# Gate adjacency in pairs, features in eight groups, biases spread over the blocks

### What does this kernel compute?

```python
h = relu(layernorm(x))
x = x + (adj @ h + beta[:, None] * h) / (adj.sum(1) + beta)[:, None] @ K0 + bias0
h = relu(layernorm(x))
messages = h @ W_msg + b_msg
q = messages @ W_q
k = messages @ W_k
gates = sigmoid(q @ k.T / sqrt(128) + gate_bias) * adj * adj
u = relu(concat([h, gates @ messages], 1) @ W_upd + b_upd)
x = x + layernorm(u) * ln_gamma + ln_beta
```

### Which lines change?

The gate adjacency is loaded by ScalarE in two halves (pairs) at units 3 and 5 instead of whole at unit 3, each with a semaphore of its own, and squared in two halves at units 9 and 12 instead of whole at unit 7; the first gate product on VectorE moves from unit 9 to 10. The features come in eight groups of four chunks instead of four groups of four and two of eight, the last ones later between the adjacency tiles; the row constants are loaded later and the weights earlier. GpSimd adds three of the biases before block 1 and the other five at unit 3 of blocks 2 to 6, and does the low parts of the features in another order. In blocks without gates VectorE takes the low parts of units 2, 5, 8 and 11; as block 0 has no low parts, this is block 1 alone. ScalarE copies the degrees at unit 0 instead of 1, and waits for the row constants at its first sigmoid instead of ahead of block 0.

```diff
@@ -37,16 +37,16 @@
 NATIVE = {b: range(UNITS) if b == 0 else (14, 15) for b in range(BLOCKS)}
 
 LO_ON_VECTOR_GATED = (3, 7, 11)
-LO_ON_VECTOR = (3, 7, 11)
-
-
-GROUP_START = [0, 4, 8, 12, 16, 24]
-GROUP_SIZE = [4, 4, 4, 4, 8, 8]
-GROUPS = len(GROUP_SIZE)
-
-X_AFTER_QUAD = {0: (1, 2), 1: (3,), 2: (4,), 3: (5,)}
-ROWS_AFTER_QUAD = 1
-WEIGHTS_AFTER_QUAD = 9
+LO_ON_VECTOR = (2, 5, 8, 11)
+
+
+GROUPS = QUADS
+GROUP_START = [g * QUAD for g in range(GROUPS)]
+GROUP_SIZE = [QUAD] * GROUPS
+
+X_AFTER_QUAD = {0: (1, 2), 1: (3,), 2: (4,), 3: (5,), 4: (6,), 5: (7,)}
+ROWS_AFTER_QUAD = 6
+WEIGHTS_AFTER_QUAD = 7
 
 GATED_FROM = 2
@@ -58,7 +58,7 @@
 ACT = mybir.ActivationFunctionType
 
-X_STATS_AT = {1: 3, 3: 4, 5: 5}
+X_STATS_AT = {1: 3, 3: 4, 5: 5, 7: 6, 9: 7}
 
 PE_G, ACT_G_HI, DVE_G_LO = 3, 7, 11
 WARM_UP = 16
@@ -66,17 +66,18 @@
 
 (PE_PROJECT, PE_TURN, PE_MESSAGE, PE_MSG_TURN, PE_OWN, PE_QUERY) = 1, 9, 11, 13, 12, 17
-(ACT_SUMS, ACT_DEG, ACT_RELU, ACT_TURNED, ACT_MSG, ACT_MSG_OUT, ACT_OWN, ACT_Q_HI) = 3, 1, 11, 14, 16, 18, 19, 21
+(ACT_SUMS, ACT_DEG, ACT_RELU, ACT_TURNED, ACT_MSG, ACT_MSG_OUT, ACT_OWN, ACT_Q_HI) = 3, 0, 11, 14, 16, 18, 19, 21
 (DVE_DEG, DVE_RESIDUAL, DVE_MSGT_LO, DVE_Q_LO) = 1, 5, 17, 20
 POOL_RSTD = 7
+POOL_BIAS, POOL_BIAS_EARLY = 3, 3
 DVE_OWN = 15
 ACT_DIAGONAL = 8
 
-ACT_LOAD = 3
-ACT_SQUARE = 7
+ACT_LOAD = (3, 5)
+ACT_SQUARE = (9, 12)
 PE_LOGITS = (3, 9)
 ACT_SIGMOID = (8, 14)
-DVE_GATE = (9, 14)
+DVE_GATE = (10, 14)
 AGGREGATE = (11, 14)
 FIRST_LATER = 1
 
@@ -181,7 +182,7 @@
         rows_landed = sem("rows_landed")
         cols_landed = sem("cols_landed")
         adj_landed = [sem(f"adj_landed{r}") for r in range(RING)]
-        gate_adj_landed = sem("gate_adj_landed")
+        gate_adj_landed = [sem(f"gate_adj_landed{pr}") for pr in range(2)]
         consts_ready = sem("consts_ready")
         ident_zeroed = sem("ident_zeroed")
         ident_ready = sem("ident_ready")
@@ -294,9 +295,9 @@
 
             eng.wait_ge(adj_landed[d % RING], 16 * (d // RING + 1))
 
-        def gate_tile_landed(eng, x):
+        def gate_pair_landed(eng, x, pr):
             if x < IN_STREAM:
-                eng.wait_ge(gate_adj_landed, 16 * (x + 1))
+                eng.wait_ge(gate_adj_landed[pr], 16 * (x + 1))
             else:
                 landed(eng, BLOCKS * QUADS + x - IN_STREAM)
 
@@ -589,10 +590,11 @@
         def _(act):
             act.dma_start(cols_sb[:, :], cols).then_inc(cols_landed, 16)
 
-            def load_gate_adj(x):
+            def load_gate_adj(x, pr):
                 if x:
-                    act.wait_ge(pair_used, 2 * x)
-                act.dma_start(gate_adj[:, :, :], adj_t[0, x]).then_inc(gate_adj_landed, 16)
+                    act.wait_ge(pair_used, 2 * (x - 1) + pr + 1)
+                act.dma_start(gate_pair(x, pr), adj_t[0, x][:, pr * PAIR:(pr + 1) * PAIR, :]).then_inc(
+                    gate_adj_landed[pr], 16)
 
             def h_group(g):
 
@@ -680,12 +682,14 @@
                 act.wait_ge(q_ready, 1)
                 act.activation(q_hi[:, :], logit_ps[:, 0, :], ACT.Copy).then_inc(q_hi_ready, 1)
 
-            def square(x):
-                gate_tile_landed(act, x)
-                act.activation(gate_tile(x), gate_tile(x), ACT.Square).then_inc(squared, 1)
+            def square(x, pr):
+                gate_pair_landed(act, x, pr)
+                act.activation(gate_pair(x, pr), gate_pair(x, pr), ACT.Square).then_inc(squared, 1)
 
             def sigmoid(x, pr):
                 m = 2 * x + pr
+                if m == 0:
+                    act.wait_ge(rows_landed, 16)
                 act.wait_ge(logit_ready, m + 1)
                 act.activation(logits_of(m)[:, :, :], logits_of(m)[:, :, :], ACT.Sigmoid, bias=GATE_BIAS,
                                scale=float(F) ** -0.5).then_inc(sig_ready, 1)
@@ -716,7 +720,6 @@
                 if g:
                     h_part_hi(g - 1)
             h_part_hi(GROUPS - 1)
-            act.wait_ge(rows_landed, 16)
             for b in range(BLOCKS):
                 for k in range(UNITS):
                     adj_hi(b, k)
@@ -724,20 +727,22 @@
                         set_diagonal(b + 1)
                     for e, place in epilogues(b, k):
                         epilogue(e, place)
-                    if k == ACT_LOAD and gated(b) is not None:
-                        load_gate_adj(gated(b))
+                    if k in ACT_LOAD and gated(b) is not None:
+                        load_gate_adj(gated(b), ACT_LOAD.index(k))
                     if b == 1 and k == ACT_G_HI:
                         act.wait_ge(g_ready, 1)
                         act.activation(g_hi[:, :], logit_ps[:, 0, 0:F], ACT.Copy).then_inc(g_hi_ready, 1)
-                    if gated(b) is not None and k == ACT_SQUARE:
-                        square(gated(b))
+                    if gated(b) is not None and k in ACT_SQUARE:
+                        square(gated(b), ACT_SQUARE.index(k))
                     for pair in gate_stage(b, k, ACT_SIGMOID):
                         sigmoid(*pair)
             message_copy(LAST - 1)
-            square(LAST - 1)
+            square(LAST - 1, 0)
+            square(LAST - 1, 1)
             copy_degrees(LAST)
             message_out(LAST - 1)
-            square(LAST)
+            square(LAST, 0)
+            square(LAST, 1)
             act.wait_ge(split_used, len(SPLIT))
             act.wait_ge(native_used, len(NATIVES))
             act.wait_ge(projected, LAST)
@@ -871,7 +876,7 @@
             def gates(x, pr):
 
                 m = 2 * x + pr
-                dve.wait_ge(squared, x + 1)
+                dve.wait_ge(squared, m + 1)
                 dve.wait_ge(sig_ready, m + 1)
                 dve.tensor_tensor(gate_pair(x, pr), gate_pair(x, pr), logits_of(m)[:, :, :],
                                   ALU.mult).then_inc(gate_ready, 1)
@@ -1003,29 +1008,20 @@
                 pool.tensor_tensor(tile_lo[:, s, :, :], adj_unit(b, k), tile_hi[:, s, :, :].bitcast(F32),
                                    ALU.subtract).then_inc(lo_pool_ready, 1)
 
-            normaliser(0, ln_group(0))
-            normaliser(1, ln_group(1))
-            normaliser(2, ln_group(2))
+            for g in range(GROUPS):
+                normaliser(g, ln_group(g))
+                if g >= 3:
+                    h_part_lo(g - 3)
             pool.wait_ge(rows_landed, 16)
-            add_bias(0)
-            normaliser(3, ln_group(3))
-            add_bias(1)
-            h_part_lo(0)
-            h_part_lo(1)
-            normaliser(4, ln_group(4))
-            add_bias(2)
-            h_part_lo(2)
-            normaliser(5, ln_group(5))
-            add_bias(3)
-            h_part_lo(3)
-            add_bias(4)
-            h_part_lo(4)
-            h_part_lo(5)
-            add_bias(5)
+            for g in range(POOL_BIAS_EARLY):
+                h_part_lo(GROUPS - 3 + g)
+                add_bias(g)
             for b in range(BLOCKS):
                 for k in range(UNITS):
                     if (b, k) in LO_POOL:
                         adj_lo(b, k)
+                    if k == POOL_BIAS and POOL_BIAS_EARLY <= b + 1 < GROUPS:
+                        add_bias(b + 1)
                     if b > 0 and k == POOL_RSTD:
                         normaliser(LN_FIRST + b - 1, LN_BLOCK)
             for half in range(2):
```

### Where does the old version spend its time?

The page is one execution under the profiler, slowest core; times in us unless marked ns, Lnnn a source line. Parts: engine busy times, 40 slices in busy tenths (PEclk is TensorE's granted clock), DMA queues, the critical chain, the costliest instruction groups (busy, mean ns, idle before and its releaser), DMA issues.

```text
span 330.4 us, 3732 instructions; the slowest of 8 cores (314.0 to 330.4 us)
## 1 busy us (share of the span) xinstructions
PE 296.3 (90%) x1197; PEld 206.5 (63%) x1197; DVE 253.4 (77%) x374; ACT 198.8 (60%) x284; POOL 250.5 (76%) x159
## 2 busy tenths in 40 slices
PE   7777988979996999779998899979998999999991
PEld 7323446756884658556686557847686668866651
DVE  1559959994998896576967987978979897991734
ACT  4444754844769644496438864596459845964541
POOL 2578989998987869299596996799698979980302
PEclk9997997979998999969999999999999999999997
DMA  7999999878699829957099754985399839930000
GB/s 177 297 324 322 331 325 332 273 237 250 193 293 332 276 79 300 334 203 268 27 308 377 276 184 160 372 315 218 110 382 364 256 116 358 394 139 0 1 2 32
DMA packets 11971, 78.77 MB, mean 238 GB/s; under 512 B 1456, under 2 KB 1712, under 8 KB 2736
## 3 DMA queue, kind: packets, MB, share of 16 engines
q1 hardware_dynamic: 10944, 72.23, 64.8%
q10 hardware_dynamic: 1008, 6.31, 5.9%
HBM read 78.27 MB, written 0.26 MB: 238 GB/s over the span
## 4 chain that ended last, share of the span: by engine, by line
PE 54%; DMA 17%; POOL 12%; ACT 8%; issue 3%; DVE 2%; SPq 2%; POOLq 0%; DVEq 0%; ACTq 0%
POOL tile_lo L1003 11%; PE agg_ps L382 9%; PE gate_agg_ps L486 8%; PE agg_ps L378 8%; PE agg_ps L379 8%; DMA gate_adj<-in_adj_t 7%; DMA x<-in_x 6%; PE agg_ps L395 6%; ACT tile_hi L617 4%; DMA adj<-in_adj_t 4%; PE scr L441 2%; PE logit_ps L378 2%; PE logit_ps L379 2%; PE logit_ps L382 2%; ACT diagonal L625 1%
## 5 line engine op out<-in xcount | busy, mean ns | idle before, releaser
L1003 POOL TENSOR_TENSOR tile_lo<-adj,tile_hi 128x1024 fp32r<-128x1024 f32 x77 | 196.3, 2579 | 35.6 <-ACT tile_hi L617 35.6
L814 DVE TENSOR_TENSOR deg_ps<-deg_ps,adj 128x1024 f32<-128x1024 f32 x112 | 137.4, 1227 | 5.0 <-DMA adj<-in_adj_t 0.5
L617 ACT ACTIVATE tile_hi<-adj 128x1024 fp32r<-128x1024 f32 x98 | 101.0, 1053 | 32.0 <-PE agg_ps L382 22.3
L382 PE MATMUL agg_ps<-tile_lo,h_hi 128*128 128x512 f32 x196 | 80.3, 410 | 14.9 <-POOL tile_lo L1003 14.8
L378 PE MATMUL agg_ps<-tile_hi,h_hi 128*128 128x512 f32 x196 | 83.7, 427 | 1.5 <-ACT tile_hi L617 1.5
L379 PE MATMUL agg_ps<-tile_hi,h_lo 128*128 128x512 f32 x196 | 78.4, 400 | 0.0
L395 PE MATMUL agg_ps<-adj,msg 128*128 128x512 f32 x120 | 56.4, 611 | 5.5 <-DMA adj<-in_adj_t 5.5
L382 PEld LDWEIGHTS agg_ps<-tile_lo,h_hi 128*128 128x128 f32 x196 | 37.9, 193 | 30.3 <-POOL tile_lo L1003 22.6
L378 PEld LDWEIGHTS agg_ps<-tile_hi,h_hi 128*128 128x128 f32 x196 | 37.9, 193 | 10.1 <-ACT tile_hi L617 2.2
L379 PEld LDWEIGHTS agg_ps<-tile_hi,h_lo 128*128 128x128 f32 x196 | 38.2, 195 | 9.3 <-issue 1.9
L395 PEld LDWEIGHTS agg_ps<-adj,msg 128*128 128x128 f32 x120 | 22.4, 195 | 32.9 <-issue 23.3
(11 more groups left out here) (114 smaller groups left out, 334.1 us busy)
## 6 DMA issues: line engine op xcount, KB each, us to landing
adj<-in_adj_t SPq DMA_DIRECT2D x66, 1024.0 KB, 10.5
gate_adj<-in_adj_t ACTq DMA_DIRECT2D x6, 1024.0 KB, 10.7
x<-in_x SPq DMA_DIRECT2D x4, 256.0 KB, 8.8
x<-in_x SPq DMA_DIRECT2D x2, 512.0 KB, 19.4
w_sb<-in_weights SPq DMA_DIRECT2D x1, 384.0 KB, 12.6
rows_sb<-in_rows SPq DMA_DIRECT2D x1, 256.5 KB, 12.8
out<-node_a SPq DMA_DIRECT2D x2, 128.0 KB, 1.7
cols_sb<-in_cols ACTq DMA_DIRECT2D x1, 16.5 KB, 3.3
```

Of the source, the lines that this page charges most:

```text
L382: return pe.matmul(dst, w_hi, m_lo, start=False, stop=stop)
L617: act.activation(tile_hi[:, tile_slot(unit), :, :], adj_unit(b, k), ACT.Copy).then_inc(hi_ready, 1)
L814: dve.tensor_tensor(deg_ps[:, :, :], deg_ps[:, :, :], here, ALU.add).then_inc(deg_added, 1)
L1003: pool.tensor_tensor(tile_lo[:, s, :, :], adj_unit(b, k), tile_hi[:, s, :, :].bitcast(F32), ALU.subtract).then_inc(lo_pool_ready, 1)
```

### How fast was the old version?

| | |
|---|---|
| time, median of 3 runs (lowest to highest) | 331.32 us (331.15 to 334.63) |
| profiled execution, its own time / span of its slowest core | 332.16 us / 330.4 us |
| spans of cores 0 to 7, us | 314.0, 326.4, 318.1, 330.4, 326.4, 315.0, 327.5, 316.3 |
| TensorE busy | 296.3 us, 90% |
| VectorE busy | 253.4 us, 77% |
| GpSimd busy | 250.5 us, 76% |
| ScalarE busy | 198.8 us, 60% |
| DMA, mean over the span | 238 GB/s (about 330 GB/s from 15 to 60 us) |
| a low part, 128 x 1024, on GpSimd / VectorE | 2579 ns / 1634 ns |
| gate adjacency, 1024 KB, issue to landing (median) | 10.7 us |

### What happened to the run time?

The edit saved 2.7% of the run time.

The changed kernel took 322.21 us (median of 4 runs, 321.81 to 323.59) against 331.38 us before, a ratio of 0.9733 with a 95% interval of 0.9697 to 0.9769. That is 9.2 us less, where 13 had been forecast, and inside the range.

What follows compares the result with a forecast made beforehand. TensorE, busy 90% of the span, was taken to be held up from block 2 on by a chain starting at the gate adjacency; 331.3 - 12 - 1 - 1 + 1 gave about 318 us, 8 in 10 between 311 and 326 us.

Steps and rivals of the forecast that it cites:

- a chain: From block 2 on, late gate adjacency delays ScalarE's square and high part, then GpSimd's low part; TensorE waits 14.8 us.
- three quarters of the wait on the slowest core: Gain of 12 us from ScalarE's 16.1 us wait for the gate adjacency, of which nearly all was expected to go.
- of halved transfers: Gate adjacency loaded in halves, with six or seven units instead of four between issue and use; removes nearly all 16.1 us.
- a fourth low part on VectorE in block 1: In block 1, one of GpSimd's six low parts, about 2.7 us each, moves to VectorE: 1 us gained.
- the smaller feature groups in the early stretch: Early stretch: bytes unchanged and the stretch full with transfers, so 1 us gained at most.
- the biases in GpSimd's blocks: Five biases of 1.27 us each move into GpSimd's blocks, with little slack; 1 us lost together with the earlier weights.
- the weights ahead of block 1's tiles: Weights pass ahead of block 1's tiles; 1 us lost together with the five moved biases.
- The way to the other side: In gated blocks GpSimd becomes the limit once ScalarE stops stalling; time stays 330 to 333 us (within 1%: 0.11).

### Why the forecast held, and why the gain was 9 us and not 13

**What bounded the kernel.** The forecast said that TensorE is held up by a chain: ScalarE waits for the gate adjacency before it squares it, its next high part comes late, GpSimd's low part comes late, TensorE stands still. That was right, and it is the main cause of the measured outcome. The gate part of the change alone (loads and squares in halves, the squares later, the first gate product one unit later) took 320.8 us, against 331.3 before; everything else in the change, without the gate part, took 333.7 us. With the gate part alone ScalarE's wait for the gate adjacency, 5.4 to 16.4 us per core before, was nothing, TensorE's wait for GpSimd's low parts between 80 and 300 us fell from 6.3 to 0.8 us (means of the cores), and block 3 from 37.1 to 33.2 us.

What the forecast did not see is that the wait for transfers stayed and changed its place. In the same window ScalarE's wait for the adjacency stream went from 0 to 9.1 us per core, nearly the 10.3 us that it had waited for the gate adjacency. There it cost TensorE less: all of TensorE's waits in that window fell from 8.2 to 4.3 us per core, and from 11.7 to 5.6 us on the four longer cores. Of the 10.5 us gained this is 6; the rest is not put down to a wait.

**Its size.** 12 us were forecast, three quarters of the wait on the slowest core; the gate part brought 10.5 us (331.3 - 320.8). One thing that was missed is a new wait: the first gate product on VectorE, a unit later, stands behind a low part of 3.2 us, and in block 2 the logits on TensorE wait for it (2.2 us on the slowest core with the gate part alone). Block 2 grew there from 37.0 to 38.2 us instead of shrinking.

**The reason given for it.** The forecast counted on more units between issue and use "of halved transfers". The halving was wrong as a reason: halves of 512 KB took 10.9 us to land and the whole of 1,024 KB 10.7 us (medians on the slowest cores), the second half being issued while the first was under way. Nor was the distance enough by itself. With the whole load kept at unit 3 and the whole square moved from unit 7 to 9, ScalarE's wait for the load fell to 2.5 us or less per core, and the kernel still took 329.9 us. TensorE stood still nearly as long as before (7.7 against 8.2 us per core between 80 and 300 us, 4.3 us with the gate part), now at the turn of the normalised block, behind ScalarE's rectified block: 6.2 us of it, against 1.8 us with the halves. The whole square of 1.9 us sits ahead of that block on ScalarE; of the halves of 1.05 us only the first does. So a later square was not enough: the gain came when half of it also stood behind the step that TensorE waits for next. A whole load with the square in halves, and a load in halves with a whole late square, were not run; whether the halved load has a share of its own stays open.

The Trainium skill ("DMA: Bandwidth & Descriptors", Anatomy of one DMA) fits a transfer issued from GpSimd by about 2 us plus its bytes at 436 GB/s; an estimate from that page for a load on its own is 4.4 us for the whole and 3.2 us for a half. The loads here, issued by ScalarE beside the busy adjacency stream, took 10.7 and 10.9 us, so the measurement decides.

**The rest of the change.** The forecast took the rest for a gain of 1 us: 1 for a fourth low part on VectorE in block 1, up to 1 for the smaller feature groups in the early stretch, less 1 for the biases in GpSimd's blocks and for the weights ahead of block 1's tiles. It cost 2.4 us by itself (333.7 against 331.3) and 1.4 us on top of the gate part (322.2 against 320.8). What was tried of it:

- The fourth low part: with three again the kernel took 324.0 us, 1.8 us more, and block 1 went from 38.4 to 40.1 us. By the block it is a gain of about the size forecast; the times do not settle it, as their intervals overlap.
- The loads ahead of block 1's tiles: block 1's first high part came at 47.2 us instead of 43.7 us (means), because row constants and weights went ahead of its tile; from 32 to 40 us the cores moved 256 GB/s instead of 315. With these two loads put back it came at 44.7 us, and the kernel took 322.4 us, no less: GpSimd was busy with its feature work until then. By themselves they are neither a gain nor a loss that shows.
- The biases: cut down to a few columns, blocks 2 to 7 took 206.7 instead of 208.2 us, somewhat more than the 1 us counted for them and the weights; the time of that run, 323.8 us, did not show it.

What makes up the remaining loss stays open. The smaller feature groups, GpSimd's new order before block 1 and the degree copy at unit 0 were not run alone. One sign that may belong to it is TensorE's granted clock in block 1: in the windows 48 to 56 and 56 to 64 us it was 0.71 to 0.88 (means of the cores) in every kernel with the rest of the change, and 0.96 to 0.99 in the three without it. What that costs was not measured apart.

**The way to the other side.** That GpSimd would become the limit once ScalarE no longer stalls came true in part. TensorE's wait for its low parts between 80 and 300 us is 4.7 us per core in the full change against 0.8 us with the gate part alone, and on the slowest core GpSimd works without a gap from 84 to 117 us, in block 2. With the spread biases cut down that wait was 2.9 us. It gave back a little and did not decide.

### What carries over to other kernels?

A wait that has gone from the profile is not yet time gained: look at where the engine waits instead, and at what the moved work now stands in front of. Where an engine runs its steps in a fixed order and one must come later, it can pay to cut it as well, so that the piece ahead of the next engine's release is short; here the whole late step gained 0.6% and the halved one 3.3%. When several edits go in together, run the one that the chain points to by itself; here it was better than the whole.

### What did the runs show of the hardware?

- Halving a load did not shorten its landing beside a busy stream: 10.9 us for 512 KB, 10.7 us for 1,024 KB (medians on the slowest cores). The second half was issued 2.3 to 4.3 us after the first; a half with no other half under way was not measured.
- The cores go in neighbouring pairs. In the profile before, one core of each of the pairs 0/1, 2/3, 4/5 and 6/7 took 326 to 330 us and the other 314 to 318 us, and the longer one had 12.5 to 16.4 us of gate wait, the other 5.4 to 7.1 us. The Trainium skill ("HBM Reference", Specifications) says that two cores of a pair share the bandwidth of their memory; the traces agree in that the difference goes by pairs. With the gate part alone the difference within a pair was 4.9 to 6.4 us, and the longer cores waited 9.0 to 17.3 us for the adjacency stream between 80 and 300 us, the shorter ones 1.6 to 6.5 us.
- In the full change TensorE's granted clock fell in block 1: 0.71 from 48 to 56 us and 0.77 from 56 to 64 us (means of the cores) against 0.98 and 0.97 before, so that a part of that stretch ran at the lower of its two levels. On core 2 TensorE had been busy for 5 and 4 tenths of the two slices from 40 to 56 us. The late first tile does not explain it alone: with the row constants and weights put back block 1's first high part came 2.5 us earlier, and the clock was 0.82 and 0.78.
